# Where integer weights are converted and stored: block 0, or blocks 1 and 2

### Which function is being tuned?

```python
x = x + attn0(layernorm(x))    # 16 heads of 64; signs as weights; causal, sigmoid(4 * scores) for softmax
x = x + ffn0(layernorm(x))     # the stage of the change
x = x + attn1(layernorm(x))    # W_qkv, band of 256 keys without softmax, layernorm
x = x + ffn1(layernorm(x))     # int8 rounded activations, ternary weights

def ffn0(x):                   # w_gate, w_up (3072, 1024) and w_down (1024, 3072) are int32 in -127..127
    gate = einsum('bsd,hd->bsh', x, w_gate / 127)
    up = einsum('bsd,hd->bsh', x, w_up / 127)
    return einsum('bsh,dh->bsd', silu(gate) * up, w_down / 127)
```

### What was edited?

Each load now carries two flags. `converts` says that it reads the integers; `stores` says that its tile goes to `wb`. For the 24 gate and up tiles, the even ones convert in blocks 0 and 1 and are stored in block 1; the odd ones convert in blocks 0, 1 and 2 and are stored in block 2. Tiles for down, q, k and v convert and store in block 0 as before. So there are 36 more conversions in place of 36 reads of `wb`, and the same 48 stores, 12 of them now in block 1 and 12 in block 2. `which` counts loads over all blocks, 64 to a block.

```diff
--- before.py
+++ after.py
@@ -175,12 +175,20 @@
 
 
 
+
     def __init__(self, which):
         self.which, self.slot, self.before, self.turn, self.last = which, None, None, 0, None
+        self.stored = 0
         n = which % LOADS
 
         self.tile = n if n < L_WD else L_WD + (n - L_WD) % 12 if n < L_QK else n - 12
-        self.converts = which < L_WT and not L_WD + 12 <= which < L_QK
+
+
+        b = which // LOADS
+        last = 1 + n % 2 if n < L_WD else 0
+        again = n >= L_WT or L_WD + 12 <= n < L_QK
+        self.converts = b <= last and not again
+        self.stores = b == last and not again
 
 
 class Plan:
@@ -235,6 +243,8 @@
             one.slot = min(range(WRING), key=lambda s: -1 if free[s] is None else place[free[s].last])
             one.before, free[one.slot] = free[one.slot], one
             turns[one.slot, one.converts] = one.turn = turns.get((one.slot, one.converts), 0) + 1
+            if one.stores:
+                turns[one.slot] = one.stored = turns.get(one.slot, 0) + 1
 
         for b in range(NB - 1):
             assert place["o", b, 7] < place["u", b + 1, 13] and place["b3", b, 3] < place["u", b + 1, 16]
@@ -247,7 +257,7 @@
             kind = {"pa": "pb", "ap": "bp"}.get(kind, "b" + kind[1])
             assert place[kind, b, i] < place[jobs[n]]
 
-        self.converted = {one.tile: one for one in self.load.values() if one.converts}
+        self.converted = {one.tile: one for one in self.load.values() if one.stores}
         todo = list(self.load.values())
         self.seq = []
         chunk, summed, stored, at = 0, -1, -1, -1
@@ -409,8 +419,8 @@
 
     if one.before is not None:
         wait_filled(e, G, one.before.last)
-        if one.before.converts:
-            e.wait_ge(G.wst[one.slot], 16 * one.before.turn)
+        if one.before.stores:
+            e.wait_ge(G.wst[one.slot], 16 * one.before.stored)
 
 
 
@@ -460,7 +470,7 @@
                 e.wait_ge(G.tst[1], 32)
             elif i % LOADS < L_WT:
                 first = P.converted[one.tile]
-                e.wait_ge(G.wst[first.slot], 16 * first.turn)
+                e.wait_ge(G.wst[first.slot], 16 * first.stored)
             e.dma_start(out=G.w[one.slot][:], in_=G.wb[one.tile]).then_inc(G.wl[one.slot], 16)
         elif kind == "st":
             wait_freed(e, G, ("z", b, i))
@@ -470,7 +480,7 @@
 
         for load in loads_of(kind, b, i):
             one = P.load[load]
-            if one.converts and load not in back:
+            if one.stores and load not in back:
                 wait_weights(e, G, load)
                 e.dma_start(out=G.wb[one.tile], in_=G.w[one.slot][:]).then_inc(G.wst[one.slot], 16)
                 back.add(load)
```

### Where does the old version spend its time?

The page is one execution under the profiler, slowest core; times in us unless marked ns, Lnnn a source line. Parts: engine busy times, 40 slices in busy tenths (PEclk is TensorE's granted clock), DMA queues, the critical chain, the costliest instruction groups (busy, mean ns, idle before and its releaser), DMA issues.

```text
span 2779.0 us, 45204 instructions; the slowest of 8 cores (2759.5 to 2779.0 us)
## 1 busy us (share of the span) xinstructions
PE 2376.4 (86%) x13098; PEld 930.4 (33%) x13098; DVE 1224.6 (44%) x2294; ACT 1276.1 (46%) x1564; POOL 297.1 (11%) x278
## 2 busy tenths in 40 slices
PE   2577587998989998998999989999999998988973
PEld 1222133333333333333333333333333333333431
DVE  3533235635474436624465333643335522166335
ACT  1132142334444455455665566656777566821020
POOL 0100021102010111002010010100101000011012
PEclk9688799999999999999999999999999999999986
DMA  8399895367335843375335663356633355222720
GB/s 202 61 216 231 208 212 154 103 220 201 127 106 167 254 127 106 118 250 168 122 114 167 215 172 107 109 172 198 182 112 115 116 176 189 91 84 99 268 89 30
DMA packets 175317, 427.64 MB, mean 154 GB/s; under 512 B 49008, under 2 KB 57200, under 8 KB 174960
## 3 DMA queue, kind: packets, MB, share of 16 engines
q1 hardware_dynamic: 168176, 399.59, 45.5%
q0 software_dynamic: 6912, 25.17, 6.1%
HBM read 389.04 MB, written 60.82 MB: 162 GB/s over the span
## 4 chain that ended last, share of the span: by engine, by line
PE 68%; DVE 13%; DMA 8%; issue 7%; ACT 3%; DVEq 1%; SPq 0%; POOL 0%; ACTq 0%; POOLq 0%
PE F L631 27%; PE F L655 11%; PE O L608 9%; PE S L592 9%; PE F L640 8%; DMA wb<-w 3%; ACT at L532 2%; PE F L615 2%; DVE st L750 2%; DVE st L751 1%; PE F L621 1%; DVE of L864 1%; PE F L672 1%; PE F L665 1%; DMA kvd<-kst 1%
## 5 line engine op out<-in xcount | busy, mean ns | idle before, releaser
L532 ACT ACTIVATE at<-S 128x1024 bf16<-128x1024 f32 (+3 forms) x1152 | 1033.2, 950 | 897.0 <-PE S L592 895.1
L631 PE MATMUL F<-fq,w 128*128 128x512 bf16 x3072 | 734.3, 388 | 32.4 <-DMA w<-wgu 10.6
L631 PEld LDWEIGHTS F<-fq,w 128*128 128x128 bf16 x3072 | 287.0, 99 | 445.0 <-issue 149.8
L608 PE MATMUL O<-at,kv 128*64 128x512 bf16 (+3 forms) x2304 | 347.0, 382 | 79.1 <-DVE of L864 78.8
L592 PE MATMUL S<-qh,kv 64*128 64x512 bf16 (+3 forms) x2304 | 347.6, 375 | 73.3 <-DVE qh L851 42.9
L655 PE MATMUL F<-w,h 128*128 128x512 bf16 x1536 | 372.0, 391 | 42.8 <-DMA w<-wd 25.4
L488 POOL TENSOR_TENSOR rs<-ve,half 128x1 f32<-128x1 f32 x160 | 114.1, 714 | 2005.2 <-DVE ve L755 2005.1
L640 PE MATMUL F<-w,fm 128*128 128x512 bf16 x1024 | 250.9, 394 | 54.1 <-DVE fm L913 51.0
L552 ACT ACTIVATE sg<-F 128x512 f32<-128x512 f32 x192 | 114.7, 597 | 306.4 <-PE F L631 298.2
L921 DVE SCALAR_TENSOR_TENSOR sg<-F,sg 128x512 f32<-128x512 f32 x192 | 132.4, 689 | 273.2 <-ACT sg L552 272.6
L631 PE MATMUL F<-fm,w 128*128 128x512 bf16 x1024 | 237.7, 382 | 9.5 <-DVE fm L913 7.6
(11 more groups left out here) (65 smaller groups left out, 1455.2 us busy)
## 6 DMA issues: line engine op xcount, KB each, us to landing
w<-wb SPq DMA_DIRECT2D x464, 512.0 KB, 4.1
kv<-kvd SPq DMA_DIRECT2D x288, 256.0 KB, 3.6
wb<-w SPq DMA_DIRECT2D x48, 512.0 KB, 12.4
x<-XIN SPq DMA_DIRECT2D x32, 512.0 KB, 7.9
XOUT<-x SPq DMA_DIRECT2D x32, 512.0 KB, 5.4
w<-wgu POOLq DMA_DIRECT2D x24, 512.0 KB, 11.7
kvd<-vst SPq DMA_DIRECT2D x32, 256.0 KB, 6.1
kvd<-kst SPq DMA_DIRECT2D x8, 1024.0 KB, 7.5
```

The costliest lines, as they stand in the source:

```text
L532: a.activation(out=G.at[g % 4][:, :, 0:n], in_=G.S[g % 2][:, :, 0:n], func=AF.Sigmoid, scale=0.5).then_inc(G.sa, 1)
L608: mm = t.matmul(G.O[64 * h:64 * h + 64, q0:512], values[:, v0:v0 + 64], G.at[g % 4][:, h, 0:512 - q0], start=p == 0, stop=p == 4 * b + 3, ...
L631: mm = t.matmul(G.F[u.bank][:], weights(load)[:, w0 + dc * 128:w0 + dc * 128 + 128], fm[:, dc, :], start=dc == 0, stop=dc == 7)
```

### How fast was the old version?

| what | value |
|---|---|
| time, median of 3 | 2777.77 us |
| profiled execution: its time, its span | 2780.81 us, 2779.0 us |
| TensorE matmul busy | 2376.4 us (86%) |
| VectorE, ScalarE, GpSimd busy | 44%, 46%, 11% |
| hardware DMA queue | 399.59 MB, 45.5% of 16 engines' span |
| software (converting) DMA queue | 25.17 MB, 6.1% |
| chain of waits: TensorE, VectorE, DMA | 68%, 13%, 8% |
| of it, stores `wb<-w` | 3% |
| gate and up of block 0, of block 1 | about 114 to 258 us, 447 to 600 us |

### What was predicted before the run?

The DMA engines were taken to bound gate and up of block 0. A gain of 27 us there, less 5 us charged for later blocks, with down unchanged, gave 2755 us, range 2738 to 2776.

### Did it help?

The kernel needs nearly the same time, 0.47% less.

The changed kernel takes 2770.24 us, median of 20 runs, against 2782.22 us for the kernel before in its 20. The ratio is 0.9953, 95% interval 0.994 to 0.9965: 13 us faster (10 to 17), where 23 were forecast. In some executions the cores of one die ran at a lower granted clock; the ratios leave these out, and of the two profiles where it happened only cores 1 to 3 are read.

The account below looks back on a forecast made before the run.

Parts of the forecast that it names:

- what bounds block 0: Gate and up of block 0: the DMA engines are the limit, at shares of 0.92 and then 1.03.
- the later work mostly hides: Blocks 1 and 2: added conversions and stores leave the DMA below full, so most of their time costs nothing.
- The freed DMA work: Gate and up of block 0: 24 stores taken out, about 1.8 us of all engines each, 42 us.
- I take a gain of 27 us: Gate and up of block 0: shorter by 27 us, limited by 32 us of idle TensorE plus some clock.
- the down stage behind it keeps its stores and its length: Down stage of block 0: still makes its stores and takes as long as before, no gain.
- the few us of clock: Gate and up of block 0: TensorE's 112 us of work gets a little shorter at a higher clock.
- the wait for the first query chunk: Gate and up of block 0: 19.3 us of TensorE's idle time is this one wait; half counted as gain.
- I charge 5 us: Blocks 1 and 2: 5 us lost to bunching and to GpSimd's norm steps waiting behind a slot.
- a DMA that stays below full: Block 1: 67 us of DMA where 60 us are used now, about 83%; block 2 gets about two thirds of that.
- the rival to it: Block 1: conversion and store latencies grow to 20 us, costing 38 us, ending near 2790 us; chance of slower 0.10.
- the bunching or the norm steps on GpSimd: Blocks 1 and 2: bunched transfers, and norm steps waiting behind a slot, together charged 5 us.

### Why was the prediction half right?

**The main cause.** The kernel is 13 us faster because 24 stores of 512 KB left a stretch of block 0 in which the DMA engines were the limit, which gave about 21 us, and the conversions and stores that came later took some 10 us back. Without the 24 stores, and without any of the later work, the kernel took 2756.55 and 2760.07 us against 2779.9: about 21 us less.

With as many bytes written at the same places from a constant tile, so that no gate or up slot waited for them, the gain was gone: ratio 1.0003 (0.9991 to 1.0015). So the transfers of the stores cost, and not the wait of gate and up slots for them: GpSimd waited 70.9 us for stores in gate and up of block 0 before (core 1) and not at all in that run, and nothing was gained. There the loss came out in the down stage: GpSimd waited 30.9 us for one store of a down tile, issued behind the writes, while the DMA share was 1.03 (core 1, 225 to 290 us). How much of it is the time of the DMA engines and how much the order in SyncE's queue is not separated; the DMA work of gate, up and down, length times share, is 241 us in the kernel before and 241 us in that one, each in 258 us.

The Trainium skill, "DMA: Bandwidth & Descriptors", section "Issuing engines are not separate DMA queues", says that transfers started by any engine run on the same 16 DMA engines and interleave. The trace agrees: a conversion on GpSimd's queue landed in 11.4 us (median, core 1) with the writes on SyncE's queue and in 8.2 us in the changed kernel, whose block 0 stores no gate or up tile.

**Right: what bounds block 0, that it gains, and that the later work mostly hides.** The freed DMA work was foreseen as 42 us. On core 1 the DMA engines worked 241 us in gate, up and down of block 0 before, and 0.83 x 126 + 0.95 x 109 = 208 us after (shares of the windows 118 to 244 and 244 to 353 us), 33 us less. That is about 1.4 us of all engines for a store, where 1.8 had been counted.

**Wrong: "I take a gain of 27 us" in gate and up, and "the down stage behind it keeps its stores and its length".** The prediction put the whole gain of block 0 into gate and up, and left the down stage as it was. Gate and up became 11 us shorter (136.7 to 125.6), so this term was 16 us too large; the down stage became 10 us shorter (119.2 to 109.0), a term that had been put at nothing. Two things were mis-read.

- The 27 was sized on one core, and on that core too it was too large. The trace that was read was of the slowest core, where gate and up took 143.9 us; on the five others with whole records they took 130.3 to 141.0 us. After the change all six lie between 124.8 and 127.5 us, near TensorE's own limit: from 184 to 241 us it is busy for 55.02 of 57 us (the slowest core after). The core that was read went from 143.9 to 126.4 us, 17.5 less. TensorE's busy time on it fell by 6 us (112.25 to 105.97), the few us of clock that had been counted. Most of what lacks to 27 is the wait for the first query chunk, of which half had been booked as gain: 19.3 us before, 17.7 after on the same core. That wait stands behind the store and reload of the keys, whose store alone took 15.8 us in the chain before and 18.0 in the chain after.
- A full DMA carries its debt on. The down stage needs 12 conversions and 12 stores, and the DMA share in it is 0.89 before and 0.95 after (core 1), so a backlog that gate and up leave is paid there. The run with the writes but free gate and up slots shows it plainly: gate and up 128.3 us, 8 shorter than before, and down 130.1 us, 11 longer.

**How far the DMA time freed is worth its length** depends on where it lies. Putting the first 12 of the 24 stores back left the kernel at 0.9933 (0.9917 to 0.9948), so they cost about 3 us of the 21 (5 by the lengths of gate, up and down) and the last 12 the rest. In the first half of the stage TensorE and the query chunk set the pace, and the DMA share is 0.76 in the changed kernel, without stores; the early stores fit into the rest.

**Mis-sized: "I charge 5 us" for blocks 1 and 2.** The later conversions and stores, added to a kernel that kept its stores in block 0, cost 0.35% (0.2 to 0.49%), about 10 us. The mechanism named, a DMA that stays below full (forecast 83%, measured 0.71 to 0.73), held, and the rival to it did not come true: conversions and stores in block 1 were to take 20 us each to land, and took 7.2 and 7.6 us (median, the slowest core after). The conversions alone cost 0.08% (-0.1 to 0.25%), with the full traffic but no slot held 0.16% (0.04 to 0.27%). What had been left out is the end of block 1's gate and up: the first reads for the down stage wait in SyncE's queue for the stores that hold their slots, 18.7 us in three waits in that run (core 1), and the down stage of block 1 grew by 3.7 us; the changed kernel has the same wait, 15.0 us. That this wait makes all of the difference is not shown, as the intervals overlap. The changed kernel is also 3.4 us longer in q, k and v of block 0 and 2.3 us in gate and up of block 1; why, no run shows, and none isolates the bunching or the norm steps on GpSimd for which the 5 us were charged.

The sum that was measured, 21 gained less about 10 paid, is near the 13 us of the change; the forecast was 27 less 5. That the total came as near as it did is in part luck: the 10 us of the down stage, which had been left out, made up for most of the 16 that gate and up fell short.

### What carries over to other kernels?

When a stretch is limited by the DMA engines, count the DMA work of the whole stretch up to where the backlog is worked off, not of one stage, and look at every core: here the slowest core's stage was 7 us longer than the median one, and its idle time overstated the gain. Ask of each transfer that is taken out whether the DMA is full where it runs: here the first 12 stores cost about 3 us and the last 12 the rest of 21. A test that takes away a wait for a slot can let transfers pile up before the next slot that waits, so look there too. When stores move to a less busy stage, look for the load that next wants their slot, above all at a change of stage where loads of another queue stand behind them.

### What did the runs show of the hardware that was not expected?

- The same conversion of 1 MB to 512 KB landed in 7.8 us (median) where the gate and up stores were gone (116 to 241 us) and in 11 to 12 us where SyncE's queue was full of them (11.2 us on core 4 before, 114 to 258 us).
- From 184 to 241 us, with TensorE busy for 55.02 of 57 us, the granted clock was 1.00; before, busy 62.36 of 74 us with stops for weight tiles, it was 0.93. So part of the 11 us in gate and up came as clock: the stage's busy time fell from 112.00 to 106.50 us on core 1 with the same matmuls.
- Six cores with the same program differ by 14 us in one DMA-limited stage (130.3 to 143.9 us) and by 3 us once it is limited by TensorE (124.8 to 127.5 us).
- With 24 writes that no slot held back, issuing one of them on SyncE's queue took 0.32 to 4.79 us (median 0.65, core 1); a store in the kernel before took 0.32 to 1.51 us to issue (median 0.38).
